# A two-layer graph network on one core: weights and an attribute loaded in another way, and the ends of both layers in another order

## The chip, the cores and the metric

The kernel runs on one core of a Trainium2 chip. The metric is the device time of one execution in microseconds, the median of several runs. The core has five engines, which run their own instruction streams and wait for each other by semaphores: TensorE (PE in the profile; PEld is its weight load), VectorE (DVE), ScalarE (ACT), GpSimd (POOL) and SyncE (SP, which here only issues DMAs). DMAs issued by SP, ScalarE and POOL land some time after their issue.

## What is computed

There are 6250 nodes with 160 features (64 scalars and 32 vectors of three components) and 106,250 edges, sorted by their destination. The reference, cut to the skeleton (`layer0` and `layer1` have a linear part of the node itself, the skip, and a part that sums messages over edges):

```python
h = jnp.maximum(_layernorm(x), 0.0)
x = x + layer0(h, z=node_vec1, src, dst, edge_attr_4, edge_attr_12, ...)
h = jnp.maximum(_layernorm(x), 0.0)
return x + layer1(h, src, dst, edge_attr_64, edge_attr_4, ...)
# a layer: rows of (h @ W) * z are gathered at src, multiplied by a weight per edge
#   (layer 0: silu(attr_12 @ W_fc1) @ W_fc2; layer 1: attr_64 @ tp_weight) and by attr_4,
#   summed over dst, multiplied by output weights; layer 0 has the factor z, layer 1 none
```

The attribute z is one float for each node.

## The kernel before

**Node phase (`first_phase`, `node_phase`, lines 295 to 721).** X is loaded in tiles of 128 nodes: batches of five tiles, ten batches. SP loads batch 0, batch 1, batches 2 and 3 together (`x_more`) and the other six (`x_loaded`). VectorE computes statistics (`bn_stats`), moments, and after ScalarE's square root a reciprocal and a shift for each batch. ScalarE normalizes a tile (L683), TensorE transposes it (L649, L650), ScalarE copies the transposes out (L688, L689), TensorE multiplies them by the table weights `ra` and `rb` (L657, L658), and ScalarE writes the product, times z, into one of two buffers of five tiles (L696). SP stores a full buffer to the table in DRAM (L543); ScalarE may write a buffer again when its store has landed. In VectorE's stream the first tile of statistics of batch q+2 comes ahead of the shift of batch q+1. POOL loads the edge data, copies it into place (L384 to L388), and writes zeros to the array of sums.

Beside that, weights are loaded. `ra[:, 0:64]` and `rb[:, 0:96]` make the table, the other halves make the skip. The skip half of `rb` is loaded with a stride of three floats (L243). VectorE scales all four parts (`scale_node_weights`) before TensorE may begin (`tensor_setup`, L404). SP's queue then holds all weights of both layers, and at last z in a flat order (L536), which is written float by float and read back as columns of 91 nodes (L546).

**Edge loops (`main_phase`).** 277 superblocks of 384 edges, in quads of four, for layer 0 and then for layer 1. For each superblock POOL issues three gathers of table rows (L1045), TensorE computes the weights of the edges (L785 or L787), VectorE multiplies (L794, L796) and makes a selection matrix (L1447, L1455), TensorE aggregates (L807), ScalarE packs, TensorE transposes (L1125) and for each quad multiplies by the output weights (`output`, L827, L828), ScalarE copies the sums (`window_sums`, L1296), SP stores them (`store_sums`, L896). Each node tile of 91 rows, three quads later, loads its sums back (`load_sums`, L913), adds them, and in layer 0 becomes table rows of layer 1: normalization (L1314), transposes, projection (L1150, L1151), `node_row` (L1327), `store_tile` (L924). `n_rows` has one buffer: the next `node_row` waits until the tile before has been stored.

**Ends of the layers.** Each engine has a hand-written `drain` after its loop: for SP L964, TensorE L1176, ScalarE L1364, VectorE L1598. They fix the order of the last superblock (quad `NQUAD - 1` has one only), the last output products and the last three or four node tiles; in layer 0 the first steps of layer 1 (`then`, `then_indices`, `then_first`, `layers[1][0]`) are mixed in. POOL's first gather of layer 1 waits for the store of the last tile. In the drain, t is the last tile.

## Time and profile before

| | us |
|---|---|
| median of three runs | 2295.92 |
| lowest, highest | 2291.28, 2298.42 |
| profiled execution, its time | 2300.83 |
| its span in the trace | 2298.7 |
| node phase, to the first gather | 134.4 |
| first to last gather of layer 0 | 134.4 to 1192.2 |
| first to last gather of layer 1 | 1225.8 to 2274.2 |

In a timeline row the first number is the start, the second the duration, then come engine and line, the operation, the tiles written and read, how many instructions the row merges, and in brackets how long the engine had been idle and what it waited for. An engine with a q is its queue, in which a DMA is issued.

### The profile page before, as it was taken

The numbers are of one execution on the slowest core, as the hardware profiler recorded it, in microseconds if no ns is written. First come the engines' busy times: TensorE is split into PE (matmuls) and PEld (weight loads), VectorE is DVE, ScalarE is ACT, GpSimd is POOL, SyncE is SP. The second block draws the span as 40 slices with busy tenths as digits, with TensorE's granted clock in tenths as the row PEclk, the third lists the DMA queues.
The fourth block names the chain that finished last, engine by engine and source line by source line (L and its number), as shares of the span: only waits on it lengthen the run. The fifth ranks groups of instructions, "written<-read, shape, count | busy, mean of one in ns | idle before, by whom it ended". The sixth has DMA issues, their size and how long they took to land.

```text
span 2298.7 us, 77075 instructions
## 1 busy us (share of the span) xinstructions
PE 2067.2 (90%) x20428; PEld 1473.9 (64%) x20428; DVE 1526.9 (66%) x5102; ACT 1281.8 (56%) x6723; POOL 1639.1 (71%) x1719
## 2 busy tenths in 40 slices
PE   4879999999999999999987999999999999999997
PEld 3656666666666666666664666666666666666665
DVE  3336777777777777777764666666666666666664
ACT  2645555555555555555543555555655556555564
POOL 3157777777777777777755777777777777777774
PEclk9999999999999999999997999999999999999999
DMA  7644444444444444444442344443444444434343
GB/s 145 161 122 128 128 130 126 123 128 130 127 124 123 129 127 124 126 129 127 124 105 64 103 108 110 107 109 104 109 110 108 107 106 109 111 106 108 105 110 78
DMA packets 265629, 267.86 MB, mean 117 GB/s; under 512 B 92226, under 2 KB 227785, under 8 KB 265455
## 3 DMA queue, kind: packets, MB, share of 16 engines
q0 software_dynamic: 82976, 147.77, 25.2%
q1 hardware_dynamic: 158712, 107.45, 16.8%
q10 hardware_dynamic: 23895, 12.09, 1.9%
q8 instruction: 21, 0.34, 0.1%
q14 instruction: 25, 0.20, 0.0%
HBM read 219.47 MB, written 47.64 MB: 116 GB/s over the span
## 4 chain that ended last, share of the span: by engine, by line
POOL 30%; issue 26%; PE 19%; DMA 11%; DVE 7%; ACT 1%; DVEq 1%; POOLq 0%; SPq 0%; ACTq 0%
POOL G L1045 30%; DMA G<-table,idx 10%; PE aps L807 7%; PE wps L787 5%; DVE Pr L794 4%; PE tps L827 2%; PE tps L1125 1%; PE wps L785 1%; DVE Pr L796 1%; DVE idx L1469 1%; PE tps L828 1%; DVE n_st L1504 1%; PE tps L1129 0%; DMA accin<-acc 0%; PE hps L780 0%
## 5 line engine op out<-in xcount | busy, mean ns | idle before, releaser
L1045 POOL DMA_INDIRECT G<-table,idx x1662 | 1602.1, 964 | 547.2 <-issue 460.9
L807 PE MATMUL aps<-Pr,S 128*32 128x160 f32 (+1 forms) x13296 | 704.0, 334 | 67.3 <-DVE Pr L794 42.3
L796 DVE TENSOR_TENSOR Pr<-wps,G 128x384 f32<-128x384 f32 x554 | 307.3, 555 | 545.8 <-DMA G<-table,idx 171.5
L807 PEld LDWEIGHTS aps<-Pr,S 128*32 128x32 f32 x13296 | 441.9, 110 | 251.8 <-issue 161.4
L794 DVE TENSOR_TENSOR Pr<-wps,G 128x288 f32<-128x288 f32 x1385 | 549.8, 446 | 0.0
L787 PE MATMUL wps<-tp_sb,query 64*128 64x224 f32 x1662 | 390.3, 368 | 0.0
L1273 ACT ACTIVATE agg_sb<-aps 128x64 f32<-128x64 f32 x554 | 122.3, 221 | 425.7 <-PE aps L807 401.5
L787 PEld LDWEIGHTS wps<-tp_sb,query 64*128 64x128 f32 x1662 | 290.9, 187 | 62.1 <-issue 48.3
L812 ACT ACTIVATE agg_sb<-aps 32x32 f32<-32x32 f32 x1662 | 313.9, 189 | 19.8
L785 PE MATMUL wps<-fc_sb,hid 100*128 100x192 f32 x1662 | 319.9, 328 | 0.0
L1455 DVE TENSOR_TENSOR S<-eq,meta_sb 128x384 f32<-128x384 f32 x554 | 306.7, 554 | 17.0 <-PE aps L807 5.0
L785 PEld LDWEIGHTS wps<-fc_sb,hid 100*128 100x128 f32 x1662 | 275.8, 191 | 0.2
L1125 PE MATMUL tps<-ident,agg_sb 128*96 128x128 f32 (+1 forms) x554 | 174.5, 315 | 92.4 <-issue 86.7
L1125 PEld LDWEIGHTS tps<-ident,agg_sb 128*96 128x96 f32 (+1 forms) x554 | 72.8, 131 | 260.5 <-issue 198.6
L1289 ACT ACTIVATE T<-tps 32x32 f32<-32x32 f32 x1108 | 201.9, 182 | 9.6
L1284 ACT ACTIVATE T<-tps 96x128 f32<-96x128 f32 (+1 forms) x554 | 152.6, 275 | 88.2 <-PE tps L1127 39.9
L827 PE MATMUL tps<-r,T 96*128 96x160 f32 (+1 forms) x1120 | 193.0, 316 | 2.9 <-ACT T L1289 2.1
L827 PEld LDWEIGHTS tps<-r,T 96*128 96x128 f32 (+1 forms) x1120 | 158.7, 192 | 49.2 <-issue 45.5
L817 ACT ACTIVATE agg_sb<-aps 32x64 f32<-32x64 f32 x831 | 165.2, 199 | 0.0
L1447 DVE TENSOR_TENSOR eq<-win,meta_sb 128x96 f32<-128x96 f32 x554 | 139.7, 252 | 11.3
L1256 ACT ACTIVATE hid<-hps 100x384 f32<-100x384 f32 x277 | 133.2, 481 | 3.5 <-PE hps L780 3.5
L1327 ACT ACTIVATE n_rows<-aps 91x320 f32<-91x320 f32 x69 | 29.9, 434 | 170.1 <-PE aps L807 140.8
(142 smaller groups left out, 1847.3 us busy)
## 6 DMA issues: line engine op xcount, KB each, us to landing
query<-query_t SPq DMA_DIRECT2D x139, 192.0 KB
G<-table,idx POOLq DMA_INDIRECT x1662
rad<-split_d SPq DMA_DIRECT2D x417, 54.0 KB
accin<-acc SPq DMA_DIRECT2D x138, 113.8 KB
acc<-sums SPq DMA_DIRECT2D x554, 20.0 KB
acc<-zero POOLq DMA_DIRECT2D x20, 400.0 KB, 4.3
acc<-zero ACTq DMA_DIRECT2D x69, 113.8 KB
split_d<-rad_p SPq DMA_DIRECT2D x70, 108.0 KB
```

Source lines behind the costliest of these rows:

```text
L785: return nc.tensor.matmul(out_ap, hid[:, j % 2, c * P:(c + 1) * P], fc2_sb[:, :], start=True, stop=True)
L787: return nc.tensor.matmul(out_ap, query[:, j // 2, e0:e0 + P], tp_sb[:, :], start=True, stop=True)
L794: return dve.tensor_tensor(out_p[:, :, col:col + 3 * V1].rearrange("p c (d v) -> p c d v", d=3), w[:, :, w_col:w_col + V1].unsqueeze(2).br ...
L796: dve.tensor_tensor(out_p[:, :, 0:2 * F].rearrange("p c (h f) -> p c h f", h=2)[:, :, :, 0:S0], w[:, :, 0:2 * S0].rearrange("p c (h f) -> ...
L807: return nc.tensor.matmul(out_ap, s_ap, p_ap[:, cols], start=start, stop=stop, tile_position=tile)
L812: last = act.activation(dst[rows, S0:S0 + V1], src[rows, S0 + c * V1:S0 + (c + 1) * V1], ACT.Copy)
L817: last = act.activation(dst[rows, S0 + V1:F].rearrange("p (m v) -> p m v", m=2), pair, ACT.Copy)
L827: nc.tensor.matmul(sums_ps(), T1[0:L.k1, k, :, :].rearrange("p q w -> p (q w)"), r1[n][0:L.k1, k, :], start=(k == 0), stop=False)
L1045: pool.indirect_dma_start(out=G[:, j, c, :], out_offset=None, in_=table[n][:, :], in_offset=bass.IndirectOffsetOnAxis(ap=idx[:, j, c:c + 1 ...
L1125: nc.tensor.transpose(tps[0:L.k1, 0:P], agg_sb[:, b, 0:L.k1], ident[:, :])
L1289: last = act.activation(T2[k * V1:(k + 1) * V1, j, :], tps[0:V1, P + k * WIN:P + (k + 1) * WIN], ACT.Copy)
L1455: dve.tensor_tensor(S[:, j % 2, :, :, :], eq[:, j % 2, :, :].unsqueeze(2).broadcast_to(shape), meta_sb[:, bass.ds(g * CHUNKS, CHUNKS), 1:5 ...
```

## The change

- **Table weights first.** The four loads of the table weights (one into `ra`, three into `rb`) and their scaling come ahead of everything. The weights of the skip have semaphores and loads of their own, later on SP's queue: `rk` is loaded in contiguous rows and put into `rb`'s columns of stride three by VectorE, in the scaling. SP loads layer 1's weights after the table stores of batches 0 and 1 (`sync_last`).
- **Attribute by transposes.** z is loaded ahead of batch 1, transposed by TensorE, copied by VectorE and stored in 50 rows of 128 floats; it is read back as 70 rows of 91, and a second transpose at the end of the node phase makes the columns (`tensor_end`, `vector_end`).
- **Zeros.** POOL writes the zeros of batch q after table row 4q + 1 instead of 5q + 1.
- **Ends of the layers.** SP stores the last sums right behind those of the quad ahead, and layer 1's first queries are loaded behind the last load of sums and ahead of the last four stores of tiles. TensorE aggregates the last superblock ahead of the output of the quad ahead and of the node tiles. ScalarE and VectorE follow: `pack` ahead of `window_sums`, the last `multiply` ahead of the tiles.
- **Identity products.** `fill` multiplies the 128x128 identity by itself into a free bank: 8 before the last aggregation of either layer, in layer 0 another 8 after tile t-2 and 6 after layer 1's first weights.

```diff
@@ -226,21 +227,22 @@
...
-NODE_LOADS, OUTPUT_LOADS = 8, 7
-
-def load_scalar_weights(eng, n, w_in):
-
-    a0, b0 = node_and_output_weights(n)[0:2]
-    eng.dma_start(ra[n][:, 0:S0], a0).then_inc(w_in, 16)
-    eng.dma_start(ra[n][:, S0:2 * S0], b0).then_inc(w_in, 16)
-
-def load_vector_weights(eng, n, w_in):
-
-    a1, b1 = node_and_output_weights(n)[2:4]
+TABLE_LOADS, SKIP_LOADS, OUTPUT_LOADS = 4, 4, 7
+
+def component_rows(c):
+    return slice(c, 3 * (V1 - 1) + c + 1, 3)
+
+def load_table_scalar(eng, n, w_in):
+    eng.dma_start(ra[n][:, 0:S0], node_and_output_weights(n)[0]).then_inc(w_in, 16)
+
+def load_table_vector(eng, n, w_in):
...
-        rows = slice(c, 3 * (V1 - 1) + c + 1, 3)
-        eng.dma_start(rb[n][rows, c * V1:(c + 1) * V1], a1).then_inc(w_in, 16)
-        eng.dma_start(rb[n][rows, 3 * V1 + c:6 * V1:3], b1).then_inc(w_in, 16)
+        eng.dma_start(rb[n][component_rows(c), c * V1:(c + 1) * V1], node_and_output_weights(n)[2]).then_inc(w_in, 16)
+
+def load_skip(eng, n, rk, k_in):
+    eng.dma_start(ra[n][:, S0:2 * S0], node_and_output_weights(n)[1]).then_inc(k_in, 16)
+    for c in range(3):
+        eng.dma_start(rk[component_rows(c), c * V1:(c + 1) * V1], node_and_output_weights(n)[3]).then_inc(k_in, 16)
...
 def load_output_weights(eng, n, u_in):
@@ -250,13 +252,18 @@
...
-def scale_node_weights(dve, n):
+def scale_table_weights(dve, n):
+
+    unit = 1.0 if n == 0 else 1.0 / NEWTON_SCALE[-1]
+    dve.tensor_scalar_mul(ra[n][:, 0:S0], ra[n][:, 0:S0], unit * S0 ** -0.5)
+    return dve.tensor_scalar_mul(rb[n][:, 0:3 * V1], rb[n][:, 0:3 * V1], unit * V1 ** -0.5)
+
+def scale_skip_weights(dve, n, rk):
...
-    dve.tensor_scalar_mul(ra[n][:, 0:S0], ra[n][:, 0:S0], unit * S0 ** -0.5)
...
-    dve.tensor_scalar_mul(rb[n][:, 0:3 * V1], rb[n][:, 0:3 * V1], unit * V1 ** -0.5)
-    return dve.tensor_scalar_mul(rb[n][:, 3 * V1:], rb[n][:, 3 * V1:], unit * skip * V1 ** -0.5)
+    return dve.tensor_scalar_mul(rb[n][:, 3 * V1:].rearrange("p (v c) -> p c v", c=3),
+                                 rk[:, :].rearrange("p (c v) -> p c v", c=3), unit * skip * V1 ** -0.5)
...
 def scale_output_weights(dve, n):
@@ -333,25 +345,35 @@
...
         def sync_setup(sp):
-            load_scalar_weights(sp, 0, w_in[0])
+            load_table_scalar(sp, 0, w_in[0])
...
         def scalar_setup(act):
...
-            load_vector_weights(act, 0, w_in[0])
+            load_table_vector(act, 0, w_in[0])
...
         def sync_next(sp):
...
+            sp.wait_ge(zt_done, 1)
+            sp.dma_start(z_flat[0:NT * P].rearrange("(t p) -> t p", p=P), zt[:, :]).then_inc(zf_out, 16)
+            sp.wait_ge(zeroed, 9)
+            load_skip(sp, 0, rk[0], k_in[0])
...
-            sp.wait_ge(zeroed, 7)
-            load_scalar_weights(sp, 1, w_in[1])
-            load_vector_weights(sp, 1, w_in[1])
+
+        def sync_last(sp):
+            load_table_scalar(sp, 1, w_in[1])
+            load_table_vector(sp, 1, w_in[1])
+            load_skip(sp, 1, rk[1], k_in[1])
...
+            sp.wait_ge(zf_out, 16)
+            sp.dma_start(z69[:, :], z_flat[0:NTILE * TR].rearrange("(t p) -> t p", p=TR)).then_inc(z69_in, 16)
...
         def sync_end(sp):
-            sp.wait_ge(w_in[1], 16 * NODE_LOADS)
+            sp.wait_ge(w_in[1], 16 * TABLE_LOADS)
+            sp.wait_ge(k_in[1], 16 * SKIP_LOADS)
+            sp.wait_ge(z69_in, 16)
...
         def gpsimd_setup(pool):
@@ -394,29 +416,39 @@
...
-            pool.wait_ge(zeroed, 7)
+            pool.wait_ge(zeroed, 9)
...
         def gpsimd_end(pool):
...
         def tensor_setup(pe):
...
-            pe.wait_ge(zeroed, 8)
+            pe.wait_ge(z_in, 16)
+            nc.tensor.transpose(tps[0:NT, 0:P], z_sb[:, :], ident[:, :]).then_inc(zt_ps, 1)
+            pe.wait_ge(zeroed, 10)
...
         def tensor_end(pe):
+            pe.wait_ge(z69_in, 16)
+            pe.wait_ge(zt_done, 1)
+            nc.tensor.transpose(tps[0:TR, 0:NTILE], z69[:, :], ident[0:NTILE, 0:NTILE]).then_inc(z1_ps, 1)
+            pe.wait_ge(z1_done, 1)
...
         def vector_setup(dve):
...
-                dve.memset(rb[n][:, :], 0.0).then_inc(zeroed, 1)
+                dve.memset(rb[n][:, 0:3 * V1], 0.0).then_inc(zeroed, 1)
+            for n in range(2):
+                dve.memset(rk[n][:, :], 0.0).then_inc(zeroed, 1)
...
         def vector_weights(dve):
-            dve.wait_ge(w_in[0], 16 * NODE_LOADS)
-            scale_node_weights(dve, 0).then_inc(zeroed, 1)
+            dve.wait_ge(w_in[0], 16 * TABLE_LOADS)
+            scale_table_weights(dve, 0).then_inc(zeroed, 1)
+            dve.wait_ge(zt_ps, 1)
+            dve.tensor_copy(zt[:, :], tps[0:NT, 0:P]).then_inc(zt_done, 1)
...
         def radial_weight_parts(dve):
@@ -431,13 +463,17 @@
...
         def output_weights_0(dve):
+            dve.wait_ge(k_in[0], 16 * SKIP_LOADS)
+            scale_skip_weights(dve, 0, rk[0])
...
         def output_weights_1(dve):
...
-            dve.wait_ge(w_in[1], 16 * NODE_LOADS)
-            scale_node_weights(dve, 1)
+            dve.wait_ge(w_in[1], 16 * TABLE_LOADS)
+            scale_table_weights(dve, 1)
+            dve.wait_ge(k_in[1], 16 * SKIP_LOADS)
+            scale_skip_weights(dve, 1, rk[1])
...
         def smallest_dst(dve):
@@ -467,6 +503,8 @@
...
         def vector_end(dve):
+            dve.wait_ge(z1_ps, 1)
+            dve.tensor_copy(z1[:, :], tps[0:TR, 0:NTILE]).then_inc(z1_done, 1)
@@ -528,12 +565,11 @@
...
             load_x(0, 1, loaded[0])
             beside["sync"](sp)
+            sp.dma_start(z_sb[:, :], z_t).then_inc(z_in, 16)
...
-            sp.dma_start(z_sb[:, :], z_t).then_inc(z_in, 16)
             load_x(2, 4, x_more)
...
             beside["sync_next"](sp)
-            sp.dma_start(z_flat.rearrange("(t p) -> p t", p=P), z_t).then_inc(zf_out, 16)
@@ -542,13 +578,11 @@
...
             batches(0)
-            sp.wait_ge(zf_out, 16)
-            sp.dma_start(z1[:, :], z_flat[0:NTILE * TR].rearrange("(t p) -> p t", p=TR)).then_inc(z1_in, 16)
+            beside["sync_last"](sp)
...
-            sp.wait_ge(z1_in, 16)
@@ -562,7 +596,7 @@
...
-                pool.wait_ge(row_done, q * BATCH + 1)
+                pool.wait_ge(row_done, q * (BATCH - 1) + 1)
                 zero_sums(q)
@@ -817,6 +851,11 @@
...
+    def fill(count):
+
+        for _ in range(count):
+            nc.tensor.matmul(hps[:, 0:P], ident[:, :], ident[:, :], start=True, stop=True)
+
     def sums_ps():
@@ -961,21 +1000,21 @@
...
-                    def drain():
+                    def drain(then):
...
                         windows_stored(last - 2)
                         load_sums(last - 2)
                         starts = [first_row(NQUAD - 2, j) for j in range(QUAD)] + [first_row(NQUAD - 1, j) for j in range(LAST)]
                         for j in range(QUAD):
                             store_sums(NQUAD - 2, j, starts[j])
-                        store_tile(last - 3)
+                        for j in range(LAST):
+                            store_sums(NQUAD - 1, j, starts[QUAD + j])
                         windows_stored(last - 1)
                         load_sums(last - 1)
-                        for j in range(LAST):
-                            store_sums(NQUAD - 1, j, starts[QUAD + j])
                         windows_stored(last)
                         load_sums(last)
-                        for t in range(last - 2, last + 1):
+                        then()
+                        for t in range(last - 3, last + 1):
@@ -1014,11 +1053,10 @@
...
-                    layers[1][0]()
-                    layers[0][2]()
+                    layers[0][2](layers[1][0])
...
-                    layers[1][2]()
+                    layers[1][2](lambda: None)
@@ -1176,18 +1214,23 @@
                     def drain(then):
...
                         transposes(last - 1, (last - 1) % 2)
+                        if n == 0:
+                            node_transposes(t - 3, last)
+                            pe.wait_ge(n_row, t - 3)
+                        fill(8)
+                        aggregate(NQUAD - 1, 0)
                         output(NQUAD - 2)
-                        if n == 0:
-                            for u in (t - 3, t - 2):
-                                tile(u, last)
-                            pe.wait_ge(n_row, t - 1)
-                        aggregate(NQUAD - 1, 0)
                         transposes(last, last % 2, NQUAD - 1)
                         output(NQUAD - 1)
+                        if n == 0:
+                            node_project(t - 3, NSUP)
+                            tile(t - 2, NSUP)
+                            fill(8)
+                            tile(t - 1, NSUP)
                         then()
                         if n == 0:
-                            for u in (t - 1, t):
-                                tile(u, NSUP)
+                            fill(6)
+                            tile(t, NSUP)
@@ -1363,24 +1406,19 @@
...
                         transposed(NQUAD - 2, QUAD - 1)
-                        window_sums(NQUAD - 2)
                         if n == 0:
...
                             node_transposed_out(t - 3)
-                            node_row(t - 3)
-                            node_norm(t - 2)
-                            node_transposed_out(t - 2)
-                            node_row(t - 2)
                         pack(last, last % 2)
+                        window_sums(NQUAD - 2)
                         transposed(NQUAD - 1, 0)
                         window_sums(NQUAD - 1)
                         if n == 0:
-                            node_norm(t - 1)
-                            node_transposed_out(t - 1)
-                            node_row(t - 1)
-                            node_norm(t)
-                            node_transposed_out(t)
-                            node_row(t)
+                            node_row(t - 3)
+                            for u in range(t - 2, t + 1):
+                                node_norm(u)
+                                node_transposed_out(u)
+                                node_row(u)
...
                         if n == 0:
@@ -1600,24 +1638,21 @@
                         if n == 0:
                             node_shift(t - 3)
                             node_skip(t - 4)
-                            node_scales(t - 2)
                             multiply(NQUAD - 1, 0)
                             then_indices()
+                            node_scales(t - 2)
                             node_skip(t - 3)
+                            node_scales(t - 1)
                             node_skip(t - 2)
-                            node_scales(t - 1)
+                            then_first()
                             node_scales(t)
-                            then_first()
                             node_skip(t - 1)
                             node_skip(t)
                         else:
-                            add_half(t - 2, 0)
-                            add_half(t - 2, 1)
                             multiply(NQUAD - 1, 0)
-                            for h in range(2):
-                                add_half(t - 1, h)
-                            for h in range(2):
-                                add_half(t, h)
+                            for u in range(t - 2, t + 1):
+                                for h in range(2):
+                                    add_half(u, h)
...

```

## Rows read from the trace of the kernel before

**Rows 1.** The page, part 4: shares of the chain that ended last, by engine.

```profile
POOL 30%; issue 26%; PE 19%; DMA 11%; DVE 7%; ACT 1%; DVEq 1%; POOLq 0%; SPq 0%; ACTq 0%
```

**Rows 2.** Waits, 0 to 135 us: engine, line, waited for, us in total, times, longest.

```profile
PE aps L649 <- DVE rb L259: 27.4, 1, 27.4
```

**Rows 3.** Timeline of the opening: start, duration, instruction, idle before it, releaser.

```profile
5.09 5.20 ACTq L243 DMA_DIRECT2D rb<-w_sc  x1
...
13.31 13.55 SPq L344 DMA_DIRECT2D fc_sb<-w_fc  x1
...
22.35 2.96 POOL L386 COPY meta_sb<-y_sb 128x3324 f32<-128x3324 f32 x1
23.39 1.97 DVE L256 TENSOR_SCALAR ra<-ra 64x64 f32<-64x64 f32 x1 [11.14 <-DMA rb<-w_sc]
25.29 1.69 POOL L388 TENSOR_TENSOR meta_sb<-dst_f,base_f 128x831 f32<-128x831 f32 x1
...
32.66 0.51 ACT L683 ACTIVATE hn<-X,shift,rstd 128x160 f32<-128x160 f32 x1
...
108.46 0.18 DVE L256 TENSOR_SCALAR ra<-ra 64x64 f32<-64x64 f32 x1
```

**Rows 4.** Line 526, 4 to 5 us: load of batches 2, 3 (`x_more`).

```profile
L526 SPq DMA_DIRECT2D X<-x x1: 917/917/917, 4.2 to 4.2; - x1
...
DMA to landing us min/median/max: 19.4/19.4/19.4
```

**Rows 5.** Timeline around the wait of ScalarE for the table store.

```profile
39.80 0.56 SPq L536 DMA_DIRECT2D z_flat<-z_t  x1
40.40 13.43 SPq L543 DMA_DIRECT2D table<-rows  x2
...
63.53 0.39 ACT L696 ACTIVATE rows<-wps,z_sb 128x160 f32<-128x160 f32 x1 [13.77 <-DMA table<-rows]
```

**Rows 6.** DMA issues, 39 to 41 and 78 to 100 us: count, KB, median us to landing.

```profile
z_flat<-z_t SPq DMA_DIRECT2D x1, 25.0 KB, 18.4
table<-rows SPq DMA_DIRECT2D x1, 400.0 KB, 22.9
...
table<-rows SPq DMA_DIRECT2D x3, 400.0 KB, 2.6
```

**Rows 7.** Waits of SP's queue, 0 to 135 us.

```profile
SPq L355 <- DMA table<-rows: 3.1, 1, 3.1
```

**Rows 8.** Timeline: identity products at main phase's start, then the seam.

```profile
133.87 5.59 PE L221 MATMUL tps<-ident 128*128 128x128 f32 x32 [7.86 <-issue]
...
1205.69 1.83 PE L807 MATMUL aps<-Pr,S 128*32 128x160 f32 x24 [0.52 <-ACT n_rows L1327]
...
1220.35 0.52 ACT L1314 ACTIVATE n_hn<-X,n_sh,n_y 91x160 f32<-91x160 f32 x1 [2.08 <-DVE n_sh L1534]
...
1223.49 2.60 PE L787 MATMUL wps<-tp_sb,query 64*128 64x224 f32 x6
...
1225.85 0.94 POOL L1045 DMA_INDIRECT G<-table,idx  x1 [32.69 <-DMA table<-n_rows]
```

**Rows 9.** Windows: length, busy us by engine (instructions), granted clock, DMA share, GB/s.

```profile
1200.00:1210.00 10.00, 6.15 (x37) 2.98 (x37) 6.42 (x32) 3.02 (x12) 0.00 (x0) 0.50 0.11 25
```

**Rows 10.** Chain in order of time, 1185 to 1240 us: start, duration, what.

```profile
1193.56 5.08 DMA accin<-acc
...
1213.51 1.41 DMA acc<-sums
1214.93 2.12 DMA accin<-acc
```

**Rows 11.** Timeline of the end.

```profile
2280.13 0.68 DVE L1499 TENSOR_TENSOR X<-accin,X 91x160 f32<-91x160 f32 x2 [4.93 <-DMA accin<-acc]
...
2281.34 2.50 PE L827 MATMUL tps<-r,T 128*128 128x160 f32 x8 [1.03 <-ACT T L1289]
...
2290.89 0.33 SPq L896 DMA_DIRECT2D acc<-sums  x1
```

11 lines of the change are left out of this document (8 added, 3 removed).

## The prediction

> **What bounds the kernel now.** I read the page first: the chain that ended last and the share of each engine. Most of the chain is POOL issuing gathers and the time "issue" between them [rows 1]. So in both edge loops the gathers, one after the other, set the pace; the change touches neither the loops nor the gathers, and I cost the loops at nothing. What can move is what lies outside them: the opening (node phase, to about 130 us), the seam between the layers, and the end. For the opening I read the waits up to 135 us, then the timeline around the two longest that lie on the path, then the DMA issues with their time to landing. For the seam and the end I read the chain in order of time, the granted clock by stretch, and the timeline.
>
> The opening has two holes. First, TensorE does nothing until 27.4 us: it waits for VectorE's scaling of the node weights [rows 2], and VectorE waits 11.14 us, to 23.39, for the last of the `rb<-w_sc` loads. That load was issued on ScalarE's queue at 5.09 and held ScalarE for 5.20 us [rows 3]. Second, ScalarE stands still for 13.77 us before it may overwrite the first buffer of table rows, at 63.53 [rows 5]: the store of batch 0 sits in SP's queue behind `z_flat<-z_t`, a store of 6400 single floats that needs 18.4 us to land; the store behind it needs 22.9, where undisturbed ones need 2.6 [rows 6].
>
> **Weights of the table first.** Removed from the path: three loads with a stride of three floats and one square load; only four loads stand before the scaling, and VectorE scales two tiles instead of four. ScalarE's queue is free after its third issue instead of at 10.29. TensorE can start at about 10 us (an estimate: the third load of the new order is issued at some 2.6 instead of 5.09, and has less ahead of it). But this is not worth 17 us, because after five tiles the next thing is late: the moments of batch 1 (tile 5 on) go through a VectorE queue in which the statistics of batch 2 come first, and these wait for the load `x_more`. It was issued at 4.2 and landed 19.4 us later, at 23.6 [rows 4]. Then come one tile's statistics, a reciprocal and the shift, three short VectorE instructions of about the 0.18 us of the one at 108.46: 24.2 for the normalization of tile 5, against 32.66 now [rows 3], 8.5 us. (After a wait the first tiles run faster, since TensorE has worked off what it had; that holds for this wait as for the one at 63.53, and cancels out.) Against the 8.5 stands VectorE beside POOL: a 64x64 scaling took 1.97 us while POOL's COPY of 22.35 ran, and 0.18 at 108.46 [rows 3]; it ended with the COPY. The shift of batch 1 now falls into the same stretch of POOL's work. If it is held to the end of the COPY (25.3), 1.1 us go; to the end of the subtraction after it (27.0), 2.8. I take half of 2.8 and reach 7.1 us; the ends are 5.7 (held to 27.0) and 11.5 (not held, and the load 3 us earlier because the column loads no longer share the DMA engines).
>
> The Trainium skill (SBUF — State Buffer, "Who interferes with whom") says that a VectorE instruction with two inputs in SBUF is locked out while GpSimd reads SBUF, not only a `tensor_scalar`. The shift is such an instruction; the row above shows the lock for a `tensor_scalar` alone. By this rule the gain would be 7.4 us, without it 8.5.
>
> **Attribute by transposes.** Removed: the 6400-float store and the 6370-float load. Added: a transpose of 50 columns at the start, a copy by VectorE, a store of rows of 512 B, later a load of rows of 364 B, a second transpose and a copy. SP gets a wait for that copy, with the skip and output weights and the first table store queued behind it; but SP stands blocked at its next issue until the X loads have drained in any case (`fc_sb`, blocked for 13.55 us to 26.86 [rows 3]), and the copy is long done. After that SP has about 13 small transfers to issue, at about the 0.56 us of the one at 39.80 [rows 5], to about 34. The store of batch 0, ready at about 30, then lands at about 37. Now it was issued at 40.40 and needed at 49.77, so 9.4 us may pass from issue to need [rows 5]; in the new order the need is at about 40. So no new wait, and the 13.8 us go; if the table store lands 3 us behind its need, 10.8 go. The 15 loads of layer 1's weights and the attribute's load go behind the store of batch 1: some 8 us of issue, in which no store is due that the next need would notice; VectorE uses these weights only in the last two batches.
>
> **End of the node phase.** The zero stores on POOL run every four rows instead of five, so the last of them no longer fall on the last table stores; SP now waits 3.1 us for the last [rows 7]. The second transpose, its copy and two waits, under 1 us, come after the last tile on TensorE and VectorE, in the shade of those 3.1. I take 0.5 us of gain; bounds -0.5 and +1.
>
> **The seam.** Now the last superblock's aggregation waits on TensorE until two node tiles are through (1205.69), its sums are stored at 1213.51, the last tile is normalized at 1220.35 and the first gather starts at 1225.85 [rows 8, 10]. TensorE has the lower clock for nearly all of this (0.50 of full: 1.2 GHz) [rows 9]. In the new order eight identity products, the aggregation and then two outputs come first. The 16 products after the barrier took 5.59 us, 0.35 each at a clock that I don't know; eight cost 2.8 us, and the aggregation can begin near 1200 by my estimate, since the first node tile's normalization no longer waits for the sums. But the first of the two outputs, which ran ahead of it until now, stands behind it (2.50 us and some more at the low clock, rows of the other layer [rows 11]), and the last sums wait until the stores of the sums before have landed. I get the last store at about 1207, 6.5 us earlier. Most of this is given back: the two query loads are now issued ahead of the store of table rows, and the rows have one buffer. A load behind these queries took 5.08 us, one without them 2.12 [rows 10]; so the store of tile t-3 lands 3.0 later than a store without them (1.41), at about 1214, and ScalarE's next row waits for it. Then VectorE still has a skip, the first selection of layer 1 with its scaling (some 1.2 us together, an estimate), and the chain of the last tile, 3.3 us from landing (1217.05) to normalization [rows 8, 10]: 1218.9, 1.5 us earlier than now. On TensorE six more identity products (2.1 us) and the first weights of layer 1 (2.60 us at the low clock [rows 8]) stand ahead of that tile; if the clock is low they end at about 1221.7 and take 2.3 us back. I take +0.5; bounds -3.5 (low clock throughout) and +3 (full clock, queries not in the way).
>
> **The end.** VectorE's last product waits 4.93 us behind a load of sums that the new order puts after it [rows 11]. But TensorE then has transposes, eight identity products (2.8 us) and the aggregation before the output that it did first until now, and the very last store (2290.89 [rows 11]) can't come before the stores of the quad ahead have landed. The two about cancel: 0, bounds -0.9 and +0.9.
>
> **Sum.** 7.1 + 13.8 + 0.5 + 0.5 + 0 = 21.9 us. Against the profiled execution, 2300.83 us with a span of 2298.7, that is 2278.9. The median of the runs shown lies 4.9 us below that execution, so I forecast 2274.0 us.
>
> **Rivals.** (a) The opening starts earlier, but stays bound by X: something that I haven't seen (the lock, a later landing) holds tile 5 to near its present time, and only the second hole goes: 2274 + 7.1 = 2281.1. For it speaks that TensorE's early start is hidden behind a load already; against it that 23.6 is a landing of the trace. (b) The identity products don't do what they are for: the clock still falls and they only lengthen the path. Seam -3.5, end -0.9 instead of +0.5 and 0: 2278.9. For it: in the seam TensorE stands still between the tiles, and the products are in two places only; against it: the aggregation and outputs follow without a gap. (c) They do it fully: seam +3, end +0.9: 2270.6. (d) Slower than before: the table stores land late all through the node phase, because the zero stores come in quicker succession and the weight loads in the middle. Each batch then waits for its buffer by its landing less 9.4 us. Seven batches must lose 22 us before the change is a loss, so each landing must pass 12.5 us; at 15 us it would be 7 x 5.6 = 39 us of waits, about 2313. Against it: stores with zero stores beside them land in 2.6 us now, and the 22.9 came behind single floats alone [rows 6].
>
> On (d) the Trainium skill (DMA: Bandwidth & Descriptors, "Issuing engines are not separate DMA queues") says that transfers of all issuing engines share the same 16 DMA engines, so POOL's zeros can delay SP's stores. The 2.6 us were measured with both under way, and weigh more here.
>
> **How the numbers follow.** Forecast 0.60; (a) 0.13; (b) 0.13; (c) 0.10; (d) 0.02; other, 0.02. The bounds of all parts add up to gains from 12 to 30 us; as they won't all fall together, 14 to 28 leave little out, and with 3 us for the spread of the runs the range is 2265 to 2284. A measurement of this kernel can tell about 0.3%, 6.9 us, from no change. All cases but (d) and a part of the rest are faster by more: 0.95; the same 0.03; slower 0.02.
>
> **What would show it.** Right: TensorE's first work near 10 us; a wait of ScalarE or VectorE for X that ends at 21 to 25; no wait for `table<-rows`; the first gather of layer 0 some 21 us earlier, and the distance from it to layer 1's first gather unchanged within 3 us. Wrong: a wait for a table store in a later batch, tile 5 normalized after 28, or the first gather of layer 1 held by the products. The prediction falls if the opening gains under 12 us.

## The result and the profile after

The changed kernel takes 2266.16 us (median of four runs, 2264.29 to 2269.09), beside a median of 2294.39 for the kernel before on the same chip: 28.2 us less, a ratio of 0.9877 with a 95% interval of 0.9857 to 0.9897. The forecast was 2274.0 with a range of 2265 to 2284: the time lies inside, close to the fast end, and the gain is 6.3 us larger than the sum of the forecast's terms. The profiled execution of after took 2264.29 us, its span is 2262.1.

Cut by POOL's gathers, which set the pace in both loops, the two traces differ like this:

| stage | before, us | after, us | difference |
|---|---|---|---|
| node phase, to the first gather of layer 0 | 134.43 | 106.51 | -27.9 |
| first to last gather of layer 0 | 1057.8 | 1052.7 | -5.1 |
| seam, last gather of layer 0 to first of layer 1 | 33.63 | 34.26 | +0.6 |
| first to last gather of layer 1 | 1048.4 | 1046.2 | -2.2 |
| end, last gather to the end of the span | 24.45 | 22.46 | -2.0 |

They sum to 36.6 us, 8.4 more than the medians differ, so part of this table is the spread between single executions. The experiments show which part: the loops and the ends. The chain of work that ended last has changed in its shares; TensorE's operations, POOL's gathers and the time "issue" still make up most of it (as in [rows 1]):

```profile
PE 36%; issue 21%; POOL 20%; DMA 10%; DVE 7%; DVEq 1%; ACT 0%; POOLq 0%; SPq 0%; ACTq 0%
```

Three of the waits of after up to 135 us (they answer to [rows 2] and to the wait in [rows 5]):

```profile
PE tps L427 <- DMA z_sb<-z_t: 7.5, 1, 7.5
...
ACT hn L717 <- DVE shift L649: 5.2, 1, 5.2
ACT rows L730 <- DMA table<-rows: 4.1, 1, 4.1
```

TensorE now begins with z's transpose at 7.5 instead of waiting 27.4 us for weights. Two waits are left on the way to the first gather. The first is that of tile 5, in the timeline of the opening (as [rows 3]):

```profile
10.41 1.47 POOL L403 CAST by_sup_f<-by_sup 70x1536 f32<-70x1536 int32 x1
10.58 1.31 DVE L642 TENSOR_TENSOR rstd<-rstd,shift 128x5 f32<-128x5 f32 x1
...
18.06 0.33 DVE L622 BATCH_NORM_STATS2 stats<-X 128x6 f32<-128x160 f32 x1 [6.16 <-DMA X<-x]
18.51 0.17 DVE L649 SCALAR_TENSOR_TENSOR shift<-mean,rstd 128x5 f32<-128x5 f32 x1
18.71 0.52 ACT L717 ACTIVATE hn<-X,shift,rstd 128x160 f32<-128x160 f32 x1 [5.22 <-DVE shift L649]
18.94 2.96 POOL L408 COPY meta_sb<-y_sb 128x3324 f32<-128x3324 f32 x1
19.63 2.29 DVE L630 TENSOR_TENSOR mean<-stats 128x5 f32<-128x5 f32 x1
```

The statistics of batch 2 wait for `x_more`, as forecast, but it lands at 18.06 and not at 23.6. The shift of batch 1 comes just ahead of POOL's COPY and takes 0.17 us; it is the next VectorE instruction with two inputs, at 19.63, that is held until the COPY ends. Among the DMA issues up to 30 us is the load of `x_more` with its time to landing, 19.4 us in [rows 4]; the issue itself comes 1.0 us earlier:

```profile
X<-x SPq DMA_DIRECT2D x1, 800.0 KB, 14.8
```

The second wait is new in its place. SP's queue, in the timeline of after:

```profile
28.95 4.31 SPq L579 DMA_DIRECT2D table<-rows  x2
33.31 0.54 SPq L236 DMA_DIRECT2D ra<-lin_w  x1
33.89 4.53 SPq L240 DMA_DIRECT2D rb<-lin_w  x3
...
48.59 3.24 SPq L253 DMA_DIRECT2D v<-lin_w  x4
51.88 0.30 SPq L371 DMA_DIRECT2D z<-z_flat  x1
52.59 9.37 SPq L579 DMA_DIRECT2D table<-rows  x3
```

And ScalarE, in the same view, with the last row of tile 9 and the first of batch 4:

```profile
32.46 0.38 ACT L730 ACTIVATE rows<-hps,z_sb 128x160 f32<-128x160 f32 x1
...
55.53 0.39 ACT L730 ACTIVATE rows<-wps,z_sb 128x160 f32<-128x160 f32 x1 [4.13 <-DMA table<-rows]
```

The store of batch 0 is issued at 28.95 and nobody waits for it: the 13.77 us of [rows 5] are gone. But SP then spends 33.31 to 52.2 on layer 1's loads and the attribute's, and the store of batch 2, whose last row was written at 41.03, is issued at 52.59. The DMA engines are busy through this: their mean busy share is 0.77 or more in every window from 33.3 to 52.2, and was 0.29 or less in those from 31 to 40 of before, where SP issued the same loads. The end of the node phase (in [rows 7] SP waited 3.1 us for the last store, now 2.3):

```profile
100.79 0.39 ACT L730 ACTIVATE rows<-hps,z_sb 128x160 f32<-128x160 f32 x1 [0.89 <-PE hps L692]
101.36 0.37 SPq L579 DMA_DIRECT2D table<-rows  x1
106.51 1.05 POOL L1083 DMA_INDIRECT G<-table,idx  x1 [21.02 <-issue]
```

From the last row to the first gather it takes 5.7 us; before, the last row is at 125.92 and the gather at 134.43, 8.5 us. What makes this difference is shown below, with the zeros.

The seam of after (to be held against [rows 8]):

```profile
1164.14 1.98 PE L857 MATMUL hps<-ident 128*128 128x128 f32 x16
...
1166.05 1.02 PE L841 MATMUL aps<-Pr,S 128*32 128x160 f32 x24
1169.34 4.49 SPq L935 DMA_DIRECT2D acc<-sums  x5
...
1175.33 1.17 SPq L924 DMA_DIRECT2D query<-query_t  x2
...
1179.79 0.43 ACT L1370 ACTIVATE n_rows<-aps 91x320 f32<-91x320 f32 x1 [4.92 <-issue]
...
1183.26 2.61 PE L821 MATMUL wps<-tp_sb,query 64*128 64x224 f32 x6
1184.53 0.52 ACT L1357 ACTIVATE n_hn<-X,n_sh,n_y 91x160 f32<-91x160 f32 x1 [0.73 <-DVE n_sh L1572]
1185.79 2.93 PE L857 MATMUL hps<-ident 128*128 128x128 f32 x12
1189.06 0.24 ACT L1363 ACTIVATE n_hTs<-aps 64x91 f32<-64x91 f32 x1 [4.01 <-PE aps L1180]
...
1193.42 0.94 POOL L1083 DMA_INDIRECT G<-table,idx  x1 [33.32 <-DMA table<-n_rows]
```

(The rows count each identity product twice: x16 are the eight, x12 the six.) The aggregation and the sums come early and at the full clock (1.02 us where [rows 8] have 1.83). Then the row of tile t-2 waits 4.92 us for the store ahead of it, which stands behind the queries, and the last tile, normalized at 1184.53, stands 4.01 us behind layer 1's first weights and the six identity products. The granted clock is 1.00 from 1165 to 1175, 0.64 to 1180 and 0.50 (1.2 GHz) from there to 1195. The end of layer 1 ([rows 11] had 2.50 us for the output):

```profile
2245.49 1.95 PE L857 MATMUL hps<-ident 128*128 128x128 f32 x16
...
2248.80 1.35 PE L866 MATMUL tps<-r,T 128*128 128x160 f32 x8
...
2250.94 4.50 SPq L935 DMA_DIRECT2D acc<-sums  x5
...
2254.66 0.30 ACT L1339 ACTIVATE sums<-tps 128x160 f32<-128x160 f32 x1 [2.41 <-DMA acc<-sums]
```

### The profile page after: what moved, and what is told of

Same layout as the page of the kernel before. It is cut to its first block, busy times and chain, and to the rows that moved or that the text cites. A ratio compares the mean times of both kernels' runs of the same rounds, so it can differ in the third digit from the quotient of the medians.

```text
span 2262.1 us, 77206 instructions
## 1 busy us (share of the span) xinstructions
PE 2070.0 (92%) x20490; PEld 1479.9 (65%) x20490; DVE 1530.5 (68%) x5106; ACT 1279.8 (57%) x6723; POOL 1631.9 (72%) x1719
## 4 chain that ended last, share of the span: by engine, by line
PE 36%; issue 21%; POOL 20%; DMA 10%; DVE 7%; DVEq 1%; ACT 0%; POOLq 0%; SPq 0%; ACTq 0%
POOL G L1083 20%; PE aps L841 12%; DMA G<-table,idx 8%; PE wps L821 7%; PE wps L819 5%; DVE Pr L828 4%; PE tps L866 4%; PE tps L1163 3%; PE hps L814 1%; PE tps L867 1%; PE tps L1165 1%; DVE Pr L830 1%; PE aps L1189 1%; DMA acc<-sums 1%; DVE idx L1507 1%
## 5 line engine op out<-in xcount | busy, mean ns | idle before, releaser
L846 ACT ACTIVATE agg_sb<-aps 32x32 f32<-32x32 f32 x1662 | 312.9, 188 | 19.4
```

Source lines behind the costliest of these rows:

```text
L846: last = act.activation(dst[rows, S0:S0 + V1], src[rows, S0 + c * V1:S0 + (c + 1) * V1], ACT.Copy)
```

## The experiments

All stage times below are from traces: the first gather of layer 0, the seam and the end as in the table above. The ratio is that to the kernel before in the same comparison.

| kernel | first gather | seam | end | ratio, 95% interval |
|---|---|---|---|---|
| before | 134.43 | 33.63 | 24.45 | 1 |
| after | 106.51 | 34.26 | 22.46 | 0.9877, 0.9857 to 0.9897 |
| opening only | 107.02 | 34.03 | 26.02 | 0.9880, 0.9862 to 0.9898 |
| layer ends only | 134.78 | 35.61 | 26.57 | 1.0001, 0.9991 to 1.0010 |
| no products | 106.63 | 34.50 | 24.14 | 0.9877, 0.9859 to 0.9895 |
| no last six products | 106.39 | 33.01 | 24.14 | 0.9877, 0.9857 to 0.9896 |
| weights first only | 129.73 | 35.56 | 23.03 | 0.9984, 0.9974 to 0.9994 |
| attribute only | 118.95 | 33.66 | 23.16 | 0.9943, 0.9923 to 0.9963 |
| zeros by five | 107.10 | 35.28 | 22.69 | 0.9900, 0.9881 to 0.9918 |
| loads spread | 103.72 | 34.19 | 22.53 | 0.9870, 0.9848 to 0.9892 |
| loads spread, shift first | 102.22 | 34.26 | 23.12 | 0.9863, 0.9846 to 0.9879 |
| queries early | 106.84 | 32.70 | 22.73 | 0.9907, 0.9880 to 0.9934 |
| last tile first | 106.68 | 32.77 | 24.24 | 0.9885, 0.9868 to 0.9902 |
| all together | 102.49 | 31.42 | 26.40 | 0.9880, 0.9862 to 0.9898 |

### Which half carries the gain: opening only, layer ends only

Opening only is the kernel before with the diff up to `zero_sums`; layer ends only is the kernel before with the diff from `fill` on.

> The change's opening (table weights first, attribute by transposes, zeros every four rows) with the layer ends of the kernel before. Theory A: the opening carries the gain; its 27.9 us between the two traces are real, and the 7.3 us by which the edge loops differ between the two profiled executions are spread. Then the time is 2267 us (2266 to 2269), the first gather of layer 0 is at 106 to 107 us, the distance from the last gather of layer 0 to the first of layer 1 is 33.6 and the end 24.4 us. Rival B: the opening gains what was forecast for it, 21.4 us, and the rest of the 28.2 us came from the layer ends, by way of the loops: 2273 us.

> The change's layer ends and identity products with the opening of the kernel before. Theory A: 2293 us (2291.5 to 2294.5): the end of layer 1 gains 2.0 us, the seam nothing (34 us). Rival B: 2288 us, since the ends bring what the opening does not.

The opening alone has a ratio of 0.9880, the ends alone 1.0001. So the whole gain is the node phase's, and theory A holds for both (0.9880 of the 2294.39 us above is 2267), apart from two stages in the traces. The seam of layer ends only is 35.61 us where 34 was expected. The end of layer 1 is 26.57 us with the new order and 26.02 with the old one here, where the pair of profiles above has 22.46 and 24.45. Over the kernels of the table the old order gives 23.0 to 26.0 and the new one 22.5 to 26.6. The 2.0 us at the end are spread. So are the 7.3 us of the loops: leaving the queries-early kernel out, the loop of layer 0 lasts 1051.3 to 1057.8 us and that of layer 1 1045.0 to 1049.0 in these executions, and the longest and the shortest of layer 0 both belong to kernels that have the layer ends of before (1057.8 before, 1051.3 weights first only).

### Do the parts of the opening add: weights first only, attribute only

Weights first only keeps the attribute's old path in the new order of loads:

```python
# sync_next
...
load_skip(sp, 0, rk[0], k_in[0])
load_output_weights(sp, 0, u_in[0])
load_table_scalar(sp, 1, w_in[1])
load_table_vector(sp, 1, w_in[1])
load_skip(sp, 1, rk[1], k_in[1])
load_output_weights(sp, 1, u_in[1])
...
# behind sync_next
sp.dma_start(z_flat.rearrange("(t p) -> p t", p=P), z_t)...
```

Attribute only keeps the old weights, loads z ahead of batch 1, and puts the store of the transposed attribute (with its wait for the copy) behind the loads of `fc_sb` and `tp_sb`, ahead of the output weights and of all weights of layer 1.

> The kernel before with the table weights first and the skip weights through a contiguous tile; the attribute is still written float by float, the zeros come every five rows, the layer ends are those of before. Theory A: the parts do not add. The rows of tiles 1 to 9 come 15 us earlier, but the first table store still stands behind the single floats in SP's queue, so that ScalarE's wait for it grows from 13.8 to 20 to 26 us; the first gather of layer 0 is at 127 to 131 us (134.4 before), the time 5 us below before. Rival B: the parts add as in the forecast: the wait stays at 13.8, the first gather is at 119 us, the time 15 us below before.

> The kernel before with the attribute by transposes alone: old order of all weights, zeros every five rows, old layer ends. Theory A: the wait of 13.8 us for the first table store is gone whole, since layer 1's weights stand ahead of the first store here and not between the stores; the first gather of layer 0 is at 120.5 us, the time 14 us below before. Rival B: the wait goes back to the stores of zeros and loads as well, and 4 us of it stay as in the changed kernel: first gather at 124.5 us.

Weights first alone: the wait for the first table store grows from 13.8 to 24.0 us, theory A. Its line among the waits up to 135 us of that kernel:

```profile
ACT rows L713 <- DMA table<-rows: 24.0, 1, 24.0
```

The first gather is at 129.73, 4.7 us earlier, while the row of tile 9 is written 15.0 us earlier than before (32.96 against 47.95). What the early start gains is eaten by a store that comes no earlier than SP's queue lets it. The attribute alone has no such wait; its first gather is at 118.95, 15.5 us earlier, 1.5 more than expected: the rows also come 3.0 us earlier, since VectorE's scaling of the weights was done earlier there, and half of that is lost again, as the rows behind the old wait had followed each other in 1.0 us instead of 1.71. Together the two are worth more than apart: 4.7 + 15.5 = 20.2 us, and 27.3 in the kernel that has both but not the quicker zeros (zeros by five, below).

### What the zeros are worth: zeros by five

```diff
-pool.wait_ge(row_done, q * (BATCH - 1) + 1)
+pool.wait_ge(row_done, q * BATCH + 1)
```

> The changed kernel with the zero stores every five rows again. Theory A: of the node phase's gain 2.8 us are the last zero stores, which no longer fall behind the last rows; with them back the first gather of layer 0 is at 109.3 us (106.5 in the changed kernel), the time 2.8 us longer. Rival B: the 2.8 us come from elsewhere (the attribute's column load, SP's last waits), or the slower succession of zeros shortens the wait of 4.1 us by as much: first gather at 105 to 107 us.

Both theories are half right. From the last row to the first gather it takes 8.6 us again, as before the change:

```profile
98.53 0.40 ACT L730 ACTIVATE rows<-hps,z_sb 128x160 f32<-128x160 f32 x1 [0.89 <-PE hps L692]
107.10 1.04 POOL L1083 DMA_INDIRECT G<-table,idx  x1 [8.61 <-issue]
```

Most of this is not the table store. At the end of the node phase all engines wait for one another, and POOL, once its zeros have landed, takes one more step, which the trace calls DRAIN (the durations here are in ns, then the first and the last start in us). In before, after and zeros by five it is:

```profile
L522 POOLq DRAIN  x1: 3335/3335/3335, 129.2 to 129.2; - x1
L559 POOLq DRAIN  x1: 3335/3335/3335, 88.8 to 88.8; - x1
L559 POOLq DRAIN  x1: 3335/3335/3335, 101.8 to 101.8; - x1
```

In before the last table store has landed at 130.2, but the DRAIN ends at 132.5, and the engines go on at 132.6. In after the DRAIN is over 12 us before the last store lands, at 104.4, and the engines go on at 104.7. So of the 2.8 us some 2.1 are the DRAIN behind the last zeros, and 0.7 the last store, which lands in 3.0 us instead of 3.7. With zeros by five the DRAIN is again the last, to 105.1, where the store has landed at 103.7.

But the last row comes 2.3 us earlier than in the changed kernel (98.53 against 100.79), because SP's loads between the table stores end earlier (the attribute's load is issued at 49.12 instead of 51.88) and the first row of batch 4, which waits for the third store in the changed kernel, follows the one before it by 2.6 us here and by 5.9 there. So the quicker zeros gain 2.8 us at the end of the phase and lose nearly as much in its middle: 0.6 us remain.

### What the second wait is: loads spread

```diff
-batches(0)
-beside["sync_last"](sp)
-with sp.Fori(1, NBATCH // 2) as i:
-    batches(i)
+for i in range(NBATCH // 2):
+    batches(i)
+    beside["sync_last"](sp, i)
```

Part 0 of layer 1's loads has the table weights, part 1 the skip weights and the attribute, part 2 the output weights.

> The changed kernel with layer 1's 15 weight loads and the attribute's load in three parts behind the second, fourth and sixth table store, instead of all behind the second. Theory A: the wait of 4.1 us for the third table store comes from the 18.6 us in which SP issues these loads; spread, it is gone, the first gather of layer 0 is at 102.4 us and the time 4 us shorter. Rival B: the stores of zeros fill the queues, and whatever SP issues between table stores holds the next one: a wait of 3 us or more appears for a later store, first gather at 105 to 107 us.

No wait for a table store is left, theory A. So the loads between the second and the third table store made the wait. How long they take goes with the stores of zeros that POOL issues beside them: the 15 loads take 8.6 us in before and in attribute only (no store of zeros), 11.4 in weights first only (four), 15.2 in zeros by five (eight) and 18.5 in after (ten). Only the last two differ in nothing but the zeros. The last row is at 98.29, and the first gather at 103.72 (102.4 expected):

```profile
98.29 0.39 ACT L732 ACTIVATE rows<-hps,z_sb 128x160 f32<-128x160 f32 x1 [0.89 <-PE hps L694]
103.72 1.04 POOL L1085 DMA_INDIRECT G<-table,idx  x1 [20.74 <-issue]
```

That is 2.8 us, not 4.1. In the changed kernel the two rows behind the wait followed in 1.03 us each instead of 1.71 (55.53, 56.56, 57.58), since TensorE had worked ahead; so the wait of 4.1 us had cost some 2.7.

### What holds tile 5, and what is late next: shift first

On the spread loads, in VectorE's stream:

```diff
-if r >= 1:
-    statistics(i + 1, b, range(r - 1, r) if r < BATCH - 1 else range(r - 1, BATCH))
+if r >= 2:
+    statistics(i + 1, b, {2: range(0, 2), 3: range(2, 3), 4: range(3, 5)}[r])
```

> The kernel with the spread loads (e8), and in VectorE's stream the first statistics of batch q+2 behind the shift of batch q+1 instead of ahead of it. Theory A: in the changed kernel tile 5 waits for the landing of batches 2 and 3 only through VectorE's queue; without that it is normalized at 13 us instead of 18.7. Batch 2 then is the next to be late: its moments stand beside POOL's copies, which held two of them for 2.29 and 1.68 us, so that tile 10 comes at 25 instead of 27.3; the first gather of layer 0 is at 101.5 us instead of 103.7. Rival B: tile 5 is held by something else (its square root, its own load), or batch 2 gives all of it back: tile 5 at 18 us, or first gather at 103 to 104 us.

Its timeline of the opening:

```profile
12.79 0.17 DVE L651 SCALAR_TENSOR_TENSOR shift<-mean,rstd 128x5 f32<-128x5 f32 x1
13.98 0.52 ACT L719 ACTIVATE hn<-X,shift,rstd 128x160 f32<-128x160 f32 x1
...
19.41 2.67 DVE L632 TENSOR_TENSOR mean<-stats 128x5 f32<-128x5 f32 x1
22.07 1.68 DVE L634 TENSOR_TENSOR rstd<-stats 128x5 f32<-128x5 f32 x1
...
24.71 0.17 DVE L651 SCALAR_TENSOR_TENSOR shift<-mean,rstd 128x5 f32<-128x5 f32 x1
25.37 0.52 ACT L719 ACTIVATE hn<-X,shift,rstd 128x160 f32<-128x160 f32 x1
```

Theory A: the shift of batch 1 is there at 12.79, tile 5 follows at 13.98, so in the changed kernel nothing but the order of VectorE's queue tied tile 5 to `x_more`. Then batch 2 binds: two additions that take 0.17 us each when VectorE is alone take 2.67 and 1.68 beside POOL's COPY and subtraction, and tile 10 comes at 25.37. The first gather is at 102.22, 1.5 us earlier than with the spread loads alone (2.2 expected).

### The seam: products, queries, the last tile

No products sets the count in `fill` to zero; no last six drops `fill(6)`. Queries early issues `layers[1][0]` of SP behind the first five quads of layer 0. Last tile first is

```diff
-then()
-if n == 0:
-    fill(6)
-    tile(t, NSUP)
+if n == 0:
+    tile(t, NSUP)
+then()
```

> The changed kernel without any identity product at the layer ends. Theory A: the six products ahead of the last tile, at the lower clock, hold the first gather of layer 1 by 2.9 us, and the eight ahead of the aggregation some 1.3 us; without them the seam is 30.5 us instead of 34.3. In the end of layer 1 the aggregation comes 1.9 us earlier, but the first output takes 2.50 instead of 1.35 us: end 22.0 us, time 2262 us. Rival B: the products keep the clock up and pay for themselves; without them the seam stays at 34 or grows to 37, the end grows to 24: 2267 to 2270 us.

> The changed kernel without the six identity products ahead of the last tile, the sixteen others kept. Theory A: the last tile's transposes start at the end of layer 1's first weights, 2.7 us earlier; the seam is 31.4 us and the time 2263.3 us. Rival B: something else holds the last tile as long (its moments on VectorE, the store of the tile before), or the clock falls further without them: seam 33.5 to 34.5 us, time 2266 us.

> The changed kernel with the two query loads of layer 1's first quad issued in the fifth quad of layer 0 instead of in the seam. Theory A: in the seam the row of tile t-2 comes 1.2 us earlier, since the store of tile t-3 is no longer behind these loads, but the last tile stays behind layer 1's first weights and the six identity products; tile t-1 gains 0.7 us, and the seam is 33.6 us (34.3 in the changed kernel). Rival B: the queries are what held the seam: 31 us or less.

> The changed kernel with the last tile on TensorE ahead of layer 1's first weights, and without the six identity products. Theory A: the last tile's transposes follow its normalization at once; its row comes 3.2 us after the start of the normalization, and the first gather of layer 1 some 3.4 us earlier than in the changed kernel: seam 30.8 us. Rival B: the tile before and the moments on VectorE keep the last tile where it is: seam 33 to 34.5 us.

Without any product the seam is 34.50 us and the ratio 0.9877, the same as with them: theory A misses, and of theory B the seam and the end came (24.14 us), but not the longer time. The eight products ahead of the aggregation do keep the clock up: without them the aggregation and the outputs of the seam run at the lower clock (this kernel's timeline; 1.02 and 1.35 us in the changed one), and the window from 1165 to 1199 has a granted clock of 0.51, nearly all of it at 1.2 GHz.

```profile
1167.15 1.83 PE L841 MATMUL aps<-Pr,S 128*32 128x160 f32 x24
...
1168.91 2.50 PE L866 MATMUL tps<-r,T 96*128 96x160 f32 x8
```

But these eight cost as much as they save. They take 1.98 us in the changed kernel's profile and 1.98 to 3.61 over the nine kernels that have them there; counted from VectorE's last multiply, the first sums are ready after 5.45 to 7.58 us with them and after 6.66 without.

The six ahead of the last tile cost what was expected, taken by themselves. Without them the last tile's copy waits 1.28 us behind the first weights instead of 4.01:

```profile
1189.47 0.24 ACT L1362 ACTIVATE n_hTs<-aps 64x91 f32<-64x91 f32 x1 [1.28 <-PE aps L1180]
```

With the tile ahead of the first weights it waits 0.60. The seams, 33.01 and 32.77 (31.4 and 30.8 expected), are only 1.2 and 1.5 us shorter than the changed kernel's, because in these two executions the eight products took 3.12 and 2.67 us and the first sums came 1.5 and 1.6 us later. Queries early cuts the wait of tile t-2's row from 4.92 to 2.55 us and gives 32.70 (33.6 expected, theory A): the queries were part of the hold, not the hold. (The seam as a whole says less: its first sums came 2.1 us later than the changed kernel's, and layer 1's first weights took 1.40 us instead of 2.61.) That kernel's ratio is higher than the changed one's, 0.9907, though the intervals overlap. In its profile the loop of layer 0 lasts 1062.2 us, and three gathers, at 211, 218 and 223 us, come 2.67, 3.84 and 2.41 us after the one before, where 1.25 is usual. TensorE had stood idle for 3.29 us up to 200.84, and its granted clock is 0.50 from 205 to 215, where an aggregation takes 1.83 us instead of 1.02. No other kernel of the table has two gathers more than 2 us apart in a loop, not even the next one, with the same edit; why TensorE stood idle is open.

### Everything together

> All of it together on the changed kernel: loads spread, shift ahead of the statistics, queries early, the last tile ahead of layer 1's first weights without the six products. Theory A: first gather of layer 0 at 101.5 us, seam 29.7 us, 9.5 us less than the changed kernel in all: 0.9835 of the kernel before. Rival B: the gains at the start and in the seam are lost again in the loops or at the end: 0.987.

The first gather is at 102.49 and the seam 31.42 us, 6.9 us together below the changed kernel (9.5 were expected, and 29.7 for the seam). The ratio does not show it: 0.9880, as the changed kernel's 0.9877. In the profile of this kernel the end is 26.40 us and the loop of layer 0 1056.3, against 22.46 and 1052.7 in the profile of after; both lie within what equal code showed above, but four runs say no more than that the gain is smaller than their spread. The lowest ratio is that of the spread loads with the shift first, 0.9863 (0.9846 to 0.9879), which is not told apart from 0.9877 (0.9857 to 0.9897). No version here is shown to beat the changed kernel.

## Why the prediction came out where it did

The sign and the place were right: the node phase carries the gain, the loops and the layer ends nothing that these runs can tell. The sum of 21.9 us was short of 28.2. All three terms of the node phase lie outside their own bounds, two above and one below, so that the time falls inside the range is in part luck: 8.4 and 2.3 us too little and 4.2 too much cancel in part.

| term | forecast (bounds) | in the two traces |
|---|---|---|
| table weights first, to the row of tile 9 | 7.1 (5.7 to 11.5) | 15.5 (47.95 to 32.46) |
| stall for the table store, removed | 13.8 (10.8) | 9.6 |
| end of the node phase | 0.5 (-0.5 to +1) | 2.8 |
| seam | +0.5 (-3.5 to +3) | -0.6; spread hides it |
| end | 0 (-0.9 to +0.9) | 2.0, which is spread |

Of its signs of being right, TensorE's start near 10 us came (the first normalized tile is transposed at 8.09). The wait for X ended at 18.06, not at 21 to 25, a wait for `table<-rows` remained, the first gather came 27.9 us earlier and not some 21, and from it to layer 1's first gather it is 4.5 us less, more than the 3 allowed and less than the spread of the loop.

- **Table weights first.** The chain was right link by link (statistics of batch 2 ahead of the shift of batch 1, waiting for `x_more`), as shift first shows by cutting it. The term that failed is the landing: the sum kept the 23.6 of the trace of before, and only a bound moved it, by 3 us. It moved by 5.5. The load is issued 1.0 us earlier and lands 4.6 us sooner after its issue. In the attribute-only kernel, which keeps the strided column loads, it needs 16.3 us, in the weights-first kernel 15.2; with the whole new opening it is 14.7 to 15.4 in all kernels, with the whole old one 18.5 and 19.4. So the difference is no spread, and the strided loads alone don't explain it; loads and order are not split further. The other 1.4 us are the lock that I priced at half of 2.8: the shift got through in 0.17. Another 1.5 us came because the first rows behind the new wait ran closer than the usual 1.71 us; the prediction let that cancel against the wait at 63.53.
- **The stall.** "Some 8 us of issue, in which no store is due that the next need would notice" is the step that failed. The 8 us are what these loads take in the trace of before: 15 of them ran from 31.17 to 39.75 there, 8.6 us, ahead of POOL's first zeros at 46.78. In after they and the attribute's load took SP from 33.31 to 52.2, 18.9 us, up to 1.66 us for one issue, with POOL's zeros under way since 32.52. The duration was read from a quiet stretch and moved into a busy one (under loads spread, five traces show it grow with the zeros). So the store of batch 2 was late, the sign that the prediction named as "a wait for a table store in a later batch". Loads spread shows the cause. That the first stall goes whole was right.
- **The two terms together.** The prediction set the first store's new landing (about 37) against the new need (about 40), and this step held: it landed at 32.0, and the row that needs its buffer was written at 34.20. What it doesn't say is that the terms hold for the two parts together only: weights first alone is worth 4.7 us, because the earlier need meets the same store.
- **End of the node phase.** The zeros were the place, but the path was another: the term was priced by SP's wait for the last table store, and that gave only 0.7 to 0.8 of the 2.8 us. The other 2.1 are POOL's DRAIN behind its last zeros, which the prediction doesn't have. And the same zeros took most of it back in the middle.
- **Seam.** Store of t-3 behind the queries, and the last tile held by the first weights and the six products: both are in the trace. The second costs 3.4 us where 2.3 were forecast (8.9 us from the last normalization to the gather, 5.5 before). At the low clock the prediction's own chain comes to 1.5 - 2.3 = -0.8, near the -0.6 measured; for the +0.5 that it took it shows no working. The sign that would speak against the forecast, the first gather held by the products, did appear. Rivals (b) and (c), that the products miss or reach their purpose, are each half true: in after the first eight hold the clock (1.00 to 1175) and gain no more than they cost, behind the other fourteen it is at 0.50 from 1180. In time neither (b), 2278.9, nor (c), 2270.6, came.
- **End.** 0 stands, as far as the spread of 4 us between profiles lets it be told; the ratio of layer ends only leaves some 2 us for seam and end together. The pair of profiles alone would have said 2.0.
- **Rival (a)**, tile 5 held near its present time, is out by 18.71. **Rival (d)** is out too: one store was late, once.

The Trainium skill (SBUF — State Buffer, "Who interferes with whom") says that a VectorE instruction with two inputs in SBUF is locked out while GpSimd reads SBUF. The rows agree, for TENSOR_TENSOR as for the scaling before: 1.31, 2.29 and, in shift first, 2.67 and 1.68 us beside POOL's work. Whether the shift itself is held hangs on some tenths of a microsecond in these traces: in after it took 0.17 us from 18.51, as a CAST of POOL's ended at 18.63; in zeros by five it took 0.67 from 18.59, to the end of the CAST that ran from 18.37 to 19.25.

The Trainium skill (DMA: Bandwidth & Descriptors, "Issuing engines are not separate DMA queues") was set beside rival (d), for the DMA engines that all issuing engines share. The DMA issues from 20 to 60 us of after agree with it: layer 1's loads of 4 KB, beside POOL's zeros, needed 7.5 us to land, layer 0's of the same size 2.9.

```profile
rk<-w_sc SPq DMA_DIRECT2D x3, 4.0 KB, 2.9
rb<-lin_w SPq DMA_DIRECT2D x3, 4.0 KB, 7.5
```

## What to carry to other kernels

Where an earlier start meets a later store, work out the new need and the new readiness of that store together; two removed waits are terms of one sum only if both go. Price a moved DMA issue by rows with the same traffic beside it: the same 15 small loads took SP 8.6 us in a quiet stretch and 18.5 beside another queue's bulk stores. Where engines wait for one another at the end of a phase, look for the engine that comes last, also among steps that don't count as busy. Before a difference of 2 to 5 us between two profiles is explained, look at how far the same stage differs between kernels in which it is the same code: here that alone was 6 us for a loop and 4 for an end.

## What was not expected of the hardware

- A load of 800 KB landed 4.6 us sooner after its issue (14.8 against 19.4) when loads of a few KB with single floats were no longer under way beside it and the order of the first loads had changed.
- The five small stores of sums at the end of layer 1 take SP some 0.3 us each, but they span 4.5 us in some executions and 6.0 to 6.5 in others of the same code (4.50 in after, 6.01 in layer ends only, 6.13 in no last six), since later ones wait for earlier ones to land. In no last six one landing took 3.07 us, where the others there and all on the chain of after took 1.4. With the products (next point) this makes most of the spread of the end.
- POOL's DRAIN at the end of the node phase took 3335 ns in all of before, after, weights first only, attribute only, zeros by five and loads spread. Where it came behind the last zeros (all but after and loads spread), it held every engine.
- Eight identity products took between 1.98 and 3.61 us at the same place, with the lower clock's duration for a part of them or for none.
